# Token tiles turned by transposing DMAs, the first two blocks kept in SBUF, and another order in the epilogue of a causal attention kernel

**Profiler page.** The page is one execution under the profiler, slowest core; times in us unless marked ns, Lnnn a source line. Parts: engine busy times, 40 slices in busy tenths (PEclk is TensorE's granted clock), DMA queues, the critical chain, the costliest instruction groups (busy, mean ns, idle before and its releaser), DMA issues.

```text
span 1938.1 us, 26196 instructions; the slowest of 8 cores (1924.4 to 1938.1 us)
## 1 busy us (share of the span) xinstructions
PE 1631.0 (84%) x8994; PEld 812.2 (42%) x9136; DVE 932.8 (48%) x1639; ACT 736.1 (38%) x1321; POOL 69.4 (4%) x127
## 2 busy tenths in 40 slices
PE   1756976977997899789997899978999979999974
PEld 1323443443443444444443444443444444444432
DVE  3243445655564546454464444554444554333463
ACT  2123443443434433443334333353333353333342
POOL 3000001001000000010000000001000001000000
PEclk9978998998999999999999999999999999999996
DMA  9994246255541754156432646325454324423101
GB/s 194 199 263 117 71 147 221 84 187 198 196 158 67 235 198 162 56 200 229 148 142 76 216 165 214 113 82 199 159 176 169 119 71 169 174 111 150 44 22 44
DMA packets 57059, 288.07 MB, mean 149 GB/s; under 512 B 7376, under 2 KB 7520, under 8 KB 46688
## 3 DMA queue, kind: packets, MB, share of 16 engines
q10 hardware_dynamic: 11232, 163.58, 23.1%
q1 hardware_dynamic: 26784, 69.22, 11.4%
q0 software_dynamic: 18912, 53.58, 10.5%
HBM read 245.02 MB, written 52.43 MB: 153 GB/s over the span
## 4 chain that ended last, share of the span: by engine, by line
PE 60%; DVE 13%; DMA 7%; ACT 7%; issue 6%; DVEq 5%; ACTq 1%; POOL 0%; SPq 0%; POOLq 0%
PE psC L374 23%; PE psB L354 9%; PE psA L354 7%; PE psT L291 5%; DVEq L756 5%; PE psB L303 4%; PE psA L303 4%; PE psC L303 3%; DVE s_bns L754 3%; DMA s_wkT<-wkT 3%; DVE s_acc L842 2%; ACT s_fb L535 2%; DVE s_xhat L776 2%; DMA vscr<-s_xhat 2%; PE psA L335 2%
## 5 line engine op out<-in xcount | busy, mean ns | idle before, releaser
L374 PE MATMUL psC<-s_ring,s_PT 128*128 128x512 bf16 x2017 | 471.5, 382 | 12.3 <-DVE s_acc L809 5.8
L543 ACT ACTIVATE s_PT<-psT 128x1024 bf16<-128x1024 bf16 (+2 forms) x144 | 137.2, 952 | 438.0 <-PE psT L291 438.0
L374 PEld LDWEIGHTS psC<-s_ring,s_PT 128*128 128x128 bf16 x2112 | 202.1, 99 | 229.3 <-issue 15.4
L809 DVE SCALAR_TENSOR_TENSOR s_acc<-s_acc,s_al,psC 128x1024 f32<-128x1024 f32 x112 | 143.4, 1280 | 285.7 <-PE psC L374 285.7
L354 PE MATMUL psA<-s_ring,s_qT 128*128 128x512 bf16 x1088 | 248.2, 381 | 1.3 <-ACT s_qT L609 1.3
L354 PE MATMUL psB<-s_ring,s_qT 128*128 128x512 bf16 (+1 forms) x1088 | 246.2, 381 | 0.0
L521 ACT ACTIVATE s_lns<-s_lns,s_cst 128x1 f32<-128x1 f32 x192 | 56.3, 293 | 474.7 <-DVE s_lns L758 238.7
L291 PE MATMUL psT<-s_ident,s_xhat 128*128 128x128 bf16 x512 | 46.5, 244 | 147.7 <-DVE s_xhat L776 126.4
L354 PEld LDWEIGHTS psB<-s_ring,s_qT 128*128 128x128 bf16 x1088 | 110.2, 102 | 125.6 <-issue 14.9
L354 PEld LDWEIGHTS psA<-s_ring,s_qT 128*128 128x128 bf16 x1088 | 106.5, 98 | 129.0 <-issue 3.4
L789 DVE TENSOR_REDUCE s_nmx<-psB 128x1 f32<-128x1024 f32 x56 | 68.5, 1223 | 81.2 <-PE psB L354 81.2
(11 more groups left out here) (144 smaller groups left out, 1913.2 us busy)
## 6 DMA issues: line engine op xcount, KB each, us to landing
s_ring<-vscr ACTq DMA_DIRECT2D x36, 2048.0 KB, 9.7
s_ring<-kscr ACTq DMA_DIRECT2D x35, 2048.0 KB, 8.6
s_xs<-xkv SPq DMA_DIRECT2D x64, 512.0 KB, 5.4
vscr<-s_xhat SPq DMA_DIRECT2D x64, 256.0 KB, 6.0
s_xres<-xkv POOLq DMA_DIRECT2D x32, 512.0 KB, 9.0
out<-s_fb POOLq DMA_DIRECT2D x32, 512.0 KB, 3.0
s_ring<-mscr ACTq DMA_DIRECT2D x7, 2048.0 KB, 9.5
kscr<-s_xT SPq DMA_DIRECT2D x56, 256.0 KB, 7.0
```

The costliest lines, as they stand in the source:

```text
L374: mm = pe.matmul(out=ps[2][:, h * 512:(h + 1) * 512], lhsT=PT[u % 2][:, k * 128:(k + 1) * 128], rhs=v[:, k * D + h * 512:k * D + (h + 1) * ...
L543: act.activation(out=dst, in_=psT[nt % 2][:, 0:n], func=AF.Copy).then_inc(done, 1)
L809: v.scalar_tensor_tensor(out=a, in0=a, scalar=f, in1=ps[2][:], op0=ALU.mult, op1=ALU.add).then_inc(v_acc, 1)
```

**Starting point.**

| | before |
|---|---|
| time, median of 3 runs | 1948.8 us (1944.92 to 1999.2) |
| profiled execution: time, span of its slowest core | 1939.68 us, 1938.1 us |
| spans of the 8 cores | 1924.4 to 1938.1 us |
| PE / DVE / ACT busy | 84% / 48% / 38% |
| mean DMA rate | 149 GB/s |

**Task.**

```python
def _L0_attn_ref(x, Wq, Wk, Wv, Wfc, bfc, gamma, beta):
    q, k, v = x @ Wq, x @ Wk, x @ Wv
    scores = jnp.einsum('bnk,bmk->bnm', q, k) * scale
    scores = jnp.where(causal, scores, -jnp.inf)
    out = jnp.einsum('bnm,bmv->bnv', jax.nn.softmax(scores, axis=-1), v)
    return _layer_norm(out + v, gamma, beta) @ Wfc + bfc
# _L0_ffn_ref: base matmul + shared low-rank path + six routed low-rank paths, top 2 of 6
x = x + _layernorm(_L0_attn_ref(_layernorm(x), ...))
x = x + _layernorm(_L0_ffn_ref(_layernorm(x), ...))
```

**Patch.** Token tiles are turned by transposing DMAs from SBUF to SBUF, issued by SyncE, in place of TensorE and ScalarE. Tiles 0 to 7 are written straight into two ring buffers (x^ and turned), and the turned tiles 8 to 15 into a third; their copies in DRAM are stored from there, later. In the epilogue the slots of the dense matmuls are permuted, the first half of the next queries is moved ahead of the transpositions of h, ScalarE's copies of h come after the copies of these queries, and the low-rank term of the feed-forward part is added in a call of its own, so that the first dense matmul stands ahead of the transposition of hw. On VectorE the statistics of the next token tile come behind the row maximum.

```diff
-ITEMS = []
-IDX = {}
-for _g in range(NG):
+
+
+RING = 4
+ITEMS = [("M", 0, 0), ("K", 0, 0), ("V", 0, 0), ("K", 1, 1), ("V", 1, 1)]
+NMADE = 4
+for _g in range(2, NG):
     ITEMS.append(("M", _g, 0))
     for _b in [_g] + list(range(_g)):
         ITEMS.append(("K", _g, _b))
         ITEMS.append(("V", _g, _b))
-for _n, _it in enumerate(ITEMS):
-    IDX[_it] = _n
-RING = 4
-
-
-def last_unit(g, b):
-    return max(u for u in range(UG[g], UG[g + 1]) if UNITS[u][2] == b)
+IDX = {_it: _n for _n, _it in enumerate(ITEMS)}
+IDX[("M", 1, 0)] = IDX[("M", 0, 0)]
+IDX[("K", 1, 0)] = IDX[("K", 0, 0)]
+IDX[("V", 1, 0)] = IDX[("V", 0, 0)]
+SLOT = [0, 1, 2, 3, 0] + [(3 + _n) % RING for _n in range(len(ITEMS) - 5)]
+NLOAD = [sum(1 for _m in range(NMADE, _n + 1) if SLOT[_m] == SLOT[_n]) for _n in range(len(ITEMS))]
+PREV = [max([_m for _m in range(_n) if SLOT[_m] == SLOT[_n]], default=None)
+        for _n in range(len(ITEMS))]
+
+
+def last_unit(n):
+
+    kind = ITEMS[n][0]
+    return max(u for u in range(NU) if IDX[(kind, UNITS[u][0], UNITS[u][2])] == n)
...
             if n == 0:
-                return a_m, NCH
+                return [(a_m, NCH)]
             if n == 1:
-                return a_xt, 8
-            return d_ring[n % RING], 16 * (n // RING + (1 if n % RING > 1 else 0))
+                return [(d_k0t, 16 * 8)]
+            if n == 2:
+                return [(v_xh, 8)]
+            if n == 3:
+                return [(d_xt[0], 16 * 4), (d_xt[1], 16 * 4)]
+            return [(d_ring[SLOT[n]], 16 * NLOAD[n])]
...
-                s = u % 2
+                s = (u + 1) % 2
...
+            def ffn_end(g, e, b):
+                t = TORD[e]
+                need(a_hw, g + 1)
                 for h in range(2):
                     mm = pe.matmul(out=ps[b][:, h * 512:(h + 1) * 512],
                                    lhsT=hwT[:, t * 128:(t + 1) * 128],
                                    rhs=l2[:, h * 512:(h + 1) * 512], start=False, stop=True)
                 mm.then_inc(p_f, 1)
...
-            pe.wait_ge(d_id, 32)
-            for k in range(8):
-                pre(k)
             score_matrix([0, 1, 2], True)
             score_matrix([3, 4, 5], False)
             score_matrix([6, 7], False)
             queries(0, range(4))
+            pe.wait_ge(d_id, 32)
             for g in range(NG):
                 u0, u1 = UG[g], UG[g + 1]
                 for u in range(u0, u1):
                     scores(u)
-                    ks = pre_tiles(g, u - u0)
-                    for k in ks[:1]:
-                        pre(k)
                     if u - 1 >= u0:
                         probs(u - 1)
                     if u - 2 >= u0:
                         values(u - 2)
-                    for k in ks[1:]:
-                        pre(k)
                 if g == 0:
                     weights()
                 yt(g, 0)
...
                     need(a_w2, NCH)
                 av_a(g, 0, 1)
                 values(u1 - 1)
-                av_o(g, 1, 2)
-                av_a(g, 1, 0)
+                av_o(g, 1, 0)
+                av_a(g, 1, 1)
                 yt(g, 3)
-                av_o(g, 2, 1)
-                av_a(g, 2, 2)
-                av_o(g, 3, 0)
-                av_a(g, 3, 1)
+                av_o(g, 2, 2)
+                av_a(g, 2, 0)
+                av_o(g, 3, 1)
+                av_a(g, 3, 2)
+                if g + 1 < NG:
+                    queries(g + 1, (0, 1))
                 if g == 0:
                     need(d_wlate, 16)
                 ht(g, 0)
                 ht(g, 1)
-                if g + 1 < NG:
-                    queries(g + 1, (0, 1))
                 claim(2, v_hw, g + 1)
                 lora_in(g, 0)
                 lora_in(g, 1)
...
                 lora_in(g, 3)
                 if g + 1 < NG:
                     queries(g + 1, (2, 3))
+                ffn(g, 0, 0)
                 need(v_hw, g + 1)
                 transposes(hw, TG, p_hw, a_hw, g + 1)
-                need(a_hw, g + 1)
-                ffn(g, 0, 2)
-                ffn(g, 1, 0)
-                ffn(g, 2, 1)
-                ffn(g, 3, 2)
+                ffn(g, 1, 1)
+                ffn_end(g, 0, 0)
+                ffn_end(g, 1, 1)
+                ffn(g, 2, 2)
+                ffn_end(g, 2, 2)
+                ffn(g, 3, 0)
+                ffn_end(g, 3, 0)
...
             for k in range(8):
                 x_rstd(k + 1)
-                x_copy(k, nt % 2)
-                nt += 1
             for j in range(3):
                 matrix_out(j, j)
             for j in range(3):
                 matrix_out(3 + j, j)
             for j in range(2):
                 matrix_out(6 + j, j)
-            ring_loads()
             for j in range(4):
                 q_out(0, j)
-            ring_loads(q=0)
+            done["q"] = 0
             for g in range(NG):
                 u0, u1 = UG[g], UG[g + 1]
                 for u in range(u0, u1):
-                    ks = pre_tiles(g, u - u0)
-                    for k in ks:
-                        x_rstd(k + 1)
-                    b = nt
-                    nt += len(ks[:1])
                     if u - 1 >= u0:
                         pt_copy(u - 1)
                     exps(u)
+                    for k in pre_tiles(g, u - u0):
+                        x_rstd(k + 1)
+                        done["x"] = k + 1
                     ring_loads(s=u, av=u - 3 if u - 3 >= u0 else u0 - 1)
-                    for k in ks[:1]:
-                        x_copy(k, b % 2)
-                    for k in ks[1:]:
-                        x_copy(k, nt % 2)
-                        nt += 1
-                    done["x"] += len(ks)
                 if g == 0:
                     for i in range(NCH):
                         tcopy(wvt[i % 2][:], D, p_wt, i + 1, a_wt)
...
                 a_norm(g, 2)
                 o_rstd(g, 3)
                 h_norm(g, 2)
-                ht_copy(g, 0)
-                ht_copy(g, 1)
                 a_norm(g, 3)
                 if g + 1 < NG:
                     q_out(g + 1, 0)
                     q_out(g + 1, 1)
+                ht_copy(g, 0)
+                ht_copy(g, 1)
                 h_norm(g, 3)
                 ht_copy(g, 2)
                 ht_copy(g, 3)
...
                     q_out(g + 1, 3)
                     ring_loads(q=g + 1)
                 tcopy(hwT[:], TG * 128, p_hw, g + 1, a_hw)
-                f_norm(g, 0, 2)
-                f_norm(g, 1, 0)
-                f_norm(g, 2, 1)
-                f_norm(g, 3, 2)
+                f_norm(g, 0, 0)
+                f_norm(g, 1, 1)
+                f_norm(g, 2, 2)
+                f_norm(g, 3, 0)
...
             def x_hat(k):
                 v.wait_ge(a_xr, k + 1)
-                if k >= 2:
-                    v.wait_ge(p_xt, k - 1)
-                    v.wait_ge(d_vst[k % 2], 16 * (k // 2))
-                v.tensor_scalar(out=xhat[k % 2][:], in0=xs[k % 3][:], scalar1=ln_col(LX, k, 0),
+                if k >= 10:
+                    v.wait_ge(d_xt[k % 2], 16 * (k // 2 - 4))
+                    v.wait_ge(d_vst[k % 2], 16 * (k // 2 - 4))
+                dst = ring[2][:, k * D:(k + 1) * D] if k < 8 else xhat[k % 2][:]
+                v.tensor_scalar(out=dst, in0=xs[k % 3][:], scalar1=ln_col(LX, k, 0),
                                 scalar2=ln_col(LX, k, 4), op0=ALU.subtract,
                                 op1=ALU.mult).then_inc(v_xh, 1)
...
-                v.wait_ge(d_xo[t], 16 * (g + 1))
+                own = tokb[:, t * D:(t + 1) * D]
+                if g == 0:
+                    own = ring[2][:, 2 * t * D:(2 * t + 1) * D]
+                else:
+                    v.wait_ge(d_xo[t], 16 * g)
                 v.drain()
                 v.scalar_tensor_tensor(out=tokb[:, t * D:(t + 1) * D], in0=acc[:, t * D:(t + 1) * D],
-                                       scalar=rl[:, t:t + 1], in1=tokb[:, t * D:(t + 1) * D],
-                                       op0=ALU.mult, op1=ALU.add).then_inc(v_y, 1)
...
-                    for k in pre_tiles(g, u - u0):
-                        x_stats(k + 1)
+                    ks = pre_tiles(g, u - u0)
+                    for k in ks[:1]:
                         x_hat(k)
                     rowmax(u)
+                    for k in ks[:1]:
+                        x_stats(k + 1)
+                    for k in ks[1:]:
+                        x_hat(k)
+                        x_stats(k + 1)
                 if g == 0:
...
-            def x_store(k):
+            def turned(k):
+
+                if k < 16:
+                    return ring[1 if k < 8 else 3][:, (k % 8) * D:(k % 8 + 1) * D]
+                return xT[k % 2][:]
+
+            def x_out(k):
                 b, s = divmod(k, 8)
+                src = ring[2][:, k * D:(k + 1) * D] if k < 8 else xhat[k % 2][:]
                 sp.wait_ge(v_xh, k + 1)
                 x_load(k + 3)
```

(139 more changed lines are left out.)

**Forecast.** The kernel was taken as bound by TensorE, busy 84% of the span. Terms 70 + 18 + 35 = 123 us off 1948.8 give 1826, with 6 back for DMA contention 1832 us, range 1790 to 1890.

**After the run.** The edit saved 3.5% of the run time.

| | before | after |
|---|---|---|
| time, median of 4 runs | 1947.89 us | 1882.12 us |
| ratio of after to before | | 0.9648, 95% interval 0.9572 to 0.9725 |
| profiled execution: time; spans of the cores | 1939.68; 1924.4 to 1938.1 us | 1875.64; 1845.0 to 1874.1 us |
| mean DMA rate; packets | 149 GB/s; 57,059 | 156 GB/s; 121,581 |

3.5% faster, 68 us of 1947.9 by the ratio. The page of after: busy times, the span in 40 slices, DMA packets and queues (q1 is SyncE's).

A forecast was written before the change was run, and what follows sets the result against it.

The forecast's parts named there:

- DMA contention: Over the whole kernel, more DMA traffic may take back 6 us of the 123 us gain, giving 1832 us.
- Token tiles: Later groups' tiles: PE transposes and waits for s_xhat shrink, 18 us at group starts, 30 small waits, 22 transposes; 70 us.
- Start and first group: Score matrix gains nothing, paced by wkT; first group's tile waits behind DMA stores shrink, 18 of some 35 us.
- Epilogues: End of each group: shorter PE waits for s_tokb, s_hwT and s_acc, 4 to 5 us in each of 8; 35 us.
- The row maximum ahead of the statistics: Group starts, VectorE backlog: row maximum moves earlier but probabilities still wait for it; 18 of some 35 us in all.
- The other side: Slower case: transposing DMAs at 25 us for each of 64 tiles make ring loads late, about 2050 us; slower 0.07.

**Why the direction was right and the gain came at little more than half its size.**

The change made the kernel 3.5% faster (ratio 0.9648, 1882 us) because it takes the 512 transpositions of token tiles, and PE's 147.7 us of idle time before them, off TensorE, keeps two blocks in SBUF, and shortens the waits of the epilogues. Other waits took part of their place: PE waited 275 us in all before and 222 after (core medians). The change gained 68 us and not the 117 that were forecast, because the DMAs that now turn the tiles cost 72 us: with plain copies of the same bytes in their place the kernel took 1806 us, 141 us less than before.

- **DMA contention, 6 us counted.** This is the step that failed: the measured cost is 72 us. The sum gave the transposing DMAs no price of their own and judged them by a plain store's 6 us to landing. In the median of the later tiles that holds, 5.4 us against 5.5 for plain copies. But among the weight loads of the start they took 23.5 us against 9.9, and between 270 and 780 us one in ten took over 17 us (over 13 with plain copies). SyncE's queue landed everything in order, so the token loads and stores behind them landed late as well, and while the DMA engines were busy an issue held SyncE for up to 16 us (1.22 us when they were free). At the start, of 33 us by which the statistics of tile 8 came later than with plain copies, 24 are late landings of loads and 9 a late issue. In the groups late stores stop VectorE, which waited 71 us for them before normalisations, against 12 before the change and 27 with plain copies (core medians). Copies of the same size as 256-byte packets, not turned, in as many packets as the transposing kernel has (912 a tile more than with plain copies), took 1831 us: 27 us of the 72 come with the packets, 45 with what else a transposing DMA does, each uncertain by the intervals (about 7 and 16 us). The Trainium skill, page Advanced Engine Details and Errata, section X-Bar Transpose (TRN2), says that transposing DMAs are as fast as regular ones. The trace agrees for the median tile of the later groups; for the whole kernel it doesn't hold, by 72 us over 64 of them.
- **Token tiles, 70 us counted in the later groups (30 in small waits, 18 at group starts, 22 of transposes).** About right in size, if the DMAs were free. With plain copies groups 1 to 6 were together 96 us shorter than before (1317 to 1220 us by the core medians); with the old epilogue put back beside them, 62 us of that remained. The real kernel was 7 us shorter in groups 1 to 3, against 42 with plain copies; as the new epilogue alone gave 12 us there, its token part kept nothing in these three groups.
- **Start and first group, together 18 us, with no gain in the score matrix.** The sum was met, 18.6 us by the core medians, but by luck: two errors cancel. The start became 11 us longer, 124.6 us to the first scores in place of 113.7. The token loads were issued late and landed late, ScalarE does the statistics of tile 8 before it copies M, and PE stood 30 us for these copies. Plain copies gave 101.0, so without the late loads the start would have gained 13 us; plain copies in 256-byte pieces gave 124.6 again. Group 0 gained 30 us, of which the new epilogue alone gives 3; how the rest divides between the blocks kept in SBUF and the transposes that left PE, no run shows.
- **Epilogues, 35 us.** Right in size: the new epilogue alone took 33 us off the kernel before, and putting the old one back into the kernel with plain copies cost 36. The waits for s_hwT (1.8 us each) and s_acc (1.7) went. The wait of 5.8 us for the fourth h did not get shorter, though the forecast counted on 1.3 us from the copies ahead of it: PE's waits for h and its copies were 58 us in all before and 59 with the new epilogue alone, where PE stands earlier, at the first use of the copied h, whose copies now come behind a normalisation and the queries' on ScalarE. The forecast did not name two more: 1.8 us in an epilogue for the slot of the last queries went, and in the changed kernel 2.7 us came at the second scores of a group, whose slot the fourth feed-forward matmul now holds.
- **The row maximum ahead of the statistics.** The forecast took 3 of 5 to 6 us at each group start for it. But the row maximum also has the normalisation in front of it, which waits for stores. With the normalisation moved behind it too, on the kernel with plain copies, the time was 1799 against 1806 us, with overlapping intervals, and PE waited as long at another instruction. How much the order gave, apart from the rest, was not measured.
- **The other side.** A transposing DMA of 25 us, for each of 64, was the way to a slower kernel. It came for the eight tiles of the start (23.5 us in the median) and not for the other 56. The measured price is 1.1 us a tile over all 64.

The clock has a part in it. PE was busy for 1613 us in the changed kernel and for 1600 with plain copies, for the same 8624 matmuls (means of the six cores with all records), at a mean granted clock of 0.939 against 0.957. So 14 of the 72 us are matmuls at a lower clock, and the rest are PE's waits, 222 against 164 us (core medians).

Open: why a transposing DMA costs 45 us beyond its packets. During 300 to 900 us the packets of SyncE's queue take 29.5% of the DMA engines' time, with 256-byte copies 23.9%, with plain ones 19.6%, which fits a longer time for each packet, but whether it comes from the turning or from writing across the partitions no run took apart. With the 256-byte copies PE was busy for 1601 us and waited 199, so 12 of the 45 us are the clock again.

**What to carry to other kernels.**

When work moves from an engine to a DMA, count what the DMA does to its queue and not only how fast it lands in the median: the packets it makes, how long it holds its issuer when the engines are busy, and which loads and stores stand behind it, as they land behind it too. Where that queue also feeds the start of the kernel, try the copy as a plain one first, output aside: the difference is the whole price, in one run. And a wait in front of an instruction on an engine that works in order isn't always won by moving it behind the next one; here the engine stood as long, and whoever needed it next waited.

**What the hardware showed.**

- A transposing DMA of a 128x1024 bf16 tile, SBUF to SBUF: 912 more packets than the plain copy; issue 1.22 us with the DMA engines free, up to 15.9 us with them busy; 5.4 us to landing in later groups (plain 5.5), 23.5 us at the start (plain 9.9, plain in 256-byte pieces 23.0).
- All DMAs that SyncE issued landed in the order of issue, 1888 of 1888 on the 8 cores. Token loads behind transposing DMAs at the start landed after 11.5 to 22.2 us, behind plain copies after 8.1 to 10.4.
- Plain DMAs with 256-byte runs hold their issuer as well, up to 10.0 us for 128 KB at the start, and even a plain load behind them took up to 7.0 us to issue; with 2 KB runs no tile copy took over 1 us on the profiled core.
- The mean granted clock was 0.951 before and 0.939 after (medians of the dies). In 300 to 900 us it was 0.94 after and 0.97 with plain copies, where PE stands less.
